# Three homes for the modulation's weights, other load order, statistics of later tiles ahead of VectorE's wait, buffers cleared by GpSimd

### What does this kernel compute?

```python
mod = silu(cond) @ w_mod + b_mod                     # (128, 6 * 288), per layer
sh_msa, sc_msa, g_msa, sh_mlp, sc_mlp, g_mlp = split(mod, 6)
xn = ln(x) * (1 + sc_msa[:, None]) + sh_msa[:, None]
q, k, v = heads(xn @ w_qkv + b_qkv)                  # layer 0: q, k = ln(q, g_q), ln(k, g_k)
o = softmax(q @ k.T * 18 ** -0.5) @ v
x = x + g_msa[:, None] * (o @ w_proj + b_proj)
xn2 = ln(x) * (1 + sc_mlp[:, None]) + sh_mlp[:, None]
x = x + g_mlp[:, None] * (gelu(xn2 @ w1 + b1) @ w2 + b2)
```

### What was edited?

1. The prologue keeps three homes for the modulation's weights, so half 2 is loaded without a wait, behind half 1 and ahead of the first piece of `x`, and half 3 waits for half 0 alone. ScalarE and VectorE take up the halves 2 and 3 earlier in their order. Of the low parts of the halves 2 and 3, GpSimd computes the first chunk and VectorE the second one; the low part of the output projection's weights goes from VectorE to GpSimd.
2. The statistics of piece 1 leave the prologue. In the attention of layer 0, step 0 computes those of the pieces 1 and 2, step i (1 to 5) those of piece i + 2, now in front of `normalised`.
3. The `vals` buffers of both layers are cleared and set by GpSimd, not by VectorE. ScalarE writes its constant rows in its first `split_x`, and its wait for all clearing at the head of a layer is replaced by waits in front of the first `values`, `queries_up` and `keys_up`; PE waits for the one PSUM bank that VectorE clears.

The diff, with a line of "..." where unchanged lines are left out:

```diff
@@ -274,7 +274,7 @@
-    HM = 3 * C
+    HM, HOMES = 3 * C, 3
     STACK = BIAS + 2
@@ -285,9 +285,9 @@
         s_hi, s_lo, s_rest = k.sb("s_hi", [P, 2, P], F32R), k.sb("s_lo", [P, 2, P], F32R), k.sb("s_rest", [P, P], F32R)
-        m_hi, m_rest, m_rest_raw = [k.sb(f"m_hi{u}", [P, 2, HM], F32R) for u in range(2)], [k.sb(f"m_rest{u}", [P, HM], F32R) for u in range(2)], [
-            k.sb(f"m_rest_raw{u}", [P, HM]) for u in range(2)]
-        m_lo, m_raw = zip(*(k.split(f"m_lo{u}", [P, 2, HM]) for u in range(2)))
+        m_hi, m_rest, m_rest_raw = [k.sb(f"m_hi{u}", [P, 2, HM], F32R) for u in range(HOMES)], [k.sb(f"m_rest{u}", [P, HM], F32R) for u in range(HOMES)], [
+            k.sb(f"m_rest_raw{u}", [P, HM]) for u in range(HOMES)]
+        m_lo, m_raw = zip(*(k.split(f"m_lo{u}", [P, 2, HM]) for u in range(HOMES)))
         rest_raw, o_raw, o_rest_raw = k.sb("rest_raw", [P, 2 * QKVH]), aw["o_raw"], k.sb("o_rest_raw", [P, C])
@@ -320,12 +320,12 @@
                     l, cols = h // 2, slice(h % 2 * HM, (h % 2 + 1) * HM)
-                    if h >= 2:
-                        sp.wait_ge(part_done, 3 * (h - 1))
-                        sp.wait_ge(m_rest_done, h - 1)
+                    if h >= HOMES:
+                        sp.wait_ge(part_done, 3 * (h - HOMES + 1))
+                        sp.wait_ge(m_rest_done, h - HOMES + 1)
                     wm = w[f"mod_w{l}"]
-                    sp.dma_start(m_raw[h % 2][:, :, :], wm[0:2 * P, cols].rearrange("(c p) n -> p c n", c=2)).then_inc(m_in[h], 16)
-                    stacked(m_rest_raw[h % 2], wm[2 * P:C, cols], w[f"mod_b{l}"][:, cols], m_in[h])
+                    sp.dma_start(m_raw[h % HOMES][:, :, :], wm[0:2 * P, cols].rearrange("(c p) n -> p c n", c=2)).then_inc(m_in[h], 16)
+                    stacked(m_rest_raw[h % HOMES], wm[2 * P:C, cols], w[f"mod_b{l}"][:, cols], m_in[h])
@@ -334,12 +334,12 @@
                 modulation_half(1)
+                modulation_half(2)
                 x_piece(sp, w, res, first, 0)
+                modulation_half(3)
                 stacked(o_rest_raw, w["o_w0"][2 * P:C, :], w["o_b0"], o_in)
...
                 x_piece(sp, w, res, first, 1)
-                modulation_half(2)
-                modulation_half(3)
                 sp.wait_ge(g_zero, 1)
@@ -353,9 +353,9 @@
                     act.wait_ge(m_in[h], 80)
-                    if h >= 2:
-                        act.wait_ge(part_done, 3 * (h - 1))
-                    u = h % 2
+                    if h >= HOMES:
+                        act.wait_ge(part_done, 3 * (h - HOMES + 1))
+                    u = h % HOMES
                     for c in range(2):
@@ -408,25 +408,25 @@
                     act.activation(wqkv_hi[:, c, :], raw[:, c, :], ACT.Copy).then_inc(hi_done, 1)
+                modulation_high(2)
                 natural(SHIFT_MLP)
...
                 adapted(SCALE_MLP)
+                modulation_high(3)
+                for n in range(2):
+                    act.wait_ge(rows_done, n + 1)
+                    act.activation(rows_hi[:, n, :], rps[:, n, 0:QKVH], ACT.Copy).then_inc(rhi_done, 1)
                 act.wait_ge(o_in, 80)
...
                 act.activation(wo_rest[0:STACK, :], o_rest_raw[0:STACK, :], ACT.Copy).then_inc(ohi_done, 1)
-                modulation_high(2)
-                for n in range(2):
-                    act.wait_ge(rows_done, n + 1)
-                    act.activation(rows_hi[:, n, :], rps[:, n, 0:QKVH], ACT.Copy).then_inc(rhi_done, 1)
+                for n, (done, rows) in enumerate(((rhi_done, rows_hi), (rlo_done, rows_lo))):
+                    act.wait_ge(done, 2)
+                    act.dma_start(dram["qkv_rows0"][n], rows[:, :, :].rearrange("p a b -> p (a b)").bitcast(F32)).then_inc(first["rows_out"], 16)
                 natural(6 + SHIFT_MSA)
...
                 gate(6 + GATE_MSA)
-                for n, (done, rows) in enumerate(((rhi_done, rows_hi), (rlo_done, rows_lo))):
-                    act.wait_ge(done, 2)
-                    act.dma_start(dram["qkv_rows0"][n], rows[:, :, :].rearrange("p a b -> p (a b)").bitcast(F32)).then_inc(first["rows_out"], 16)
-                modulation_high(3)
                 adapted(6 + SHIFT_MSA)
@@ -440,12 +440,10 @@
                 def modulated(m):
-                    h, u = m // 3, m // 3 % 2
+                    h, u = m // 3, m // 3 % HOMES
                     pe.wait_ge(m_hi_done, 3 * (h + 1))
-                    if h == 0:
-                        pe.wait_ge(m_lo_done, 2)
-                    else:
-                        pe.wait_ge(m_lo_later, 2 * h)
+                    pe.wait_ge(m_lo_done, (2, 2, 3, 4)[h])
+                    wait(pe, m_lo_later, (0, 2, 3, 4)[h])
                     pe.wait_ge(m_rest_done, h + 1)
@@ -495,7 +493,11 @@
                     dve.wait_ge(m_hi_done, 3 * h + 3)
-                    low_bias(dve, m_rest[h % 2][2 * REST:STACK, :], m_rest_raw[h % 2][2 * REST:STACK, :], pick[2 * REST:STACK, :]).then_inc(m_rest_done, 1)
+                    low_bias(dve, m_rest[h % HOMES][2 * REST:STACK, :], m_rest_raw[h % HOMES][2 * REST:STACK, :], pick[2 * REST:STACK, :]).then_inc(m_rest_done, 1)
...
+                def second_chunk(h):
+                    u = h % HOMES
+                    dve.tensor_tensor(m_lo[u][:, 1, :], m_raw[u][:, 1, :], m_hi[u][:, 1, :], ALU.subtract).then_inc(m_lo_done, 1)
@@ -536,38 +538,40 @@
                     dve.tensor_tensor(wqkv_lo[:, c, :], raw[:, c, :], wqkv_hi[:, c, :], ALU.subtract).then_inc(lo_done, 1)
+                modulation_rest(2)
+                second_chunk(2)
                 piece_statistics(dve, res, first, 0)
-                modulation_rest(2)
                 for n in range(2):
...
                     dve.tensor_tensor(rows_lo[:, n, :], rps[:, n, 0:QKVH], rows_hi[:, n, :], ALU.subtract).then_inc(rlo_done, 1)
+                modulation_rest(3)
+                second_chunk(3)
                 dve.wait_ge(ohi_done, 2)
-                dve.tensor_tensor(wo_lo[:, :, :], o_raw[:, :, :], wo_hi[:, :, :], ALU.subtract)
                 low_bias(dve, wo_rest[2 * REST:STACK, :], o_rest_raw[2 * REST:STACK, :], pick[2 * REST:STACK, :])
-                piece_statistics(dve, res, first, 1)
-                modulation_rest(3)
                 dve.wait_ge(g_in, 128)
...
             def _(pool):
-                def modulation_low(h):
-                    for c in range(2):
+                def modulation_low(h, chunks):
+                    u = h % HOMES
+                    for c in range(chunks):
                         pool.wait_ge(m_hi_done, 3 * h + c + 1)
-                        pool.tensor_tensor(m_lo[h % 2][:, c, :], m_raw[h % 2][:, c, :], m_hi[h % 2][:, c, :], ALU.subtract).then_inc(m_lo_later, 1)
+                        pool.tensor_tensor(m_lo[u][:, c, :], m_raw[u][:, c, :], m_hi[u][:, c, :], ALU.subtract).then_inc(m_lo_later, 1)
...
                 pool.memset(res["mhalf"][:, :], -0.5).then_inc(first["rs_done"], 1)
-                modulation_low(1)
+                modulation_low(1, 2)
                 pool.wait_ge(rest_done, 1)
                 pool.tensor_copy(wqkv_rest[1][0:BIAS, :], wqkv_rest[0][0:BIAS, :])
-                modulation_low(2)
+                modulation_low(2, 1)
+                modulation_low(3, 1)
+                pool.wait_ge(ohi_done, 1)
+                pool.tensor_tensor(wo_lo[:, :, :], o_raw[:, :, :], wo_hi[:, :, :], ALU.subtract)
                 piece_factors(pool, res, first, 0)
-                modulation_low(3)
-                piece_factors(pool, res, first, 1)
@@ -621,7 +625,7 @@
         s = {n: k.sem(n) for n in (
-            "started", "zero", "init", "xn", "xT", "scaled", "xs", "xhi", "xlo", "qkv", "sq", "ss", "vh", "rr", "qraw", "qks", "vals",
+            "started", "zero", "cleared", "init", "xn", "xT", "scaled", "xs", "xhi", "xlo", "qkv", "sq", "ss", "vh", "rr", "qraw", "qks", "vals",
             "qTt", "kTt", "qTe", "kTe", "scoreA", "score", "mx", "sub", "exp", "prT1", "prT2", "prT1e", "prT2e", "pv", "rc", "o",
@@ -658,6 +662,10 @@
+        def later(i):
...
+            return () if not isinstance(i, int) or i > PIECES - 3 else (1, 2) if i == 0 else (i + 2,)
@@ -743,8 +751,14 @@
                     pool.memset(qks[u][:, :, :, HD:HS], 0.0).then_inc(s["init"], 1)
+                for v in vals:
+                    pool.memset(v[:, :, :, :, :], 0.0).then_inc(s["started"], 1)
                 pool.memset(three_halves[:, :], 1.5).then_inc(s["started"], 1)
-                pool.wait_ge(s["started"], 1)
+                pool.wait_ge(s["started"], TURN + 1)
+                for v in vals:
+                    for j in range(2):
+                        pool.memset(v[j * L:(j + 1) * L, :, :, j, HD:VW], 1.0).then_inc(s["init"], 1)
+                pool.wait_ge(s["init"], 2 + 2 * TURN)
@@ -807,8 +821,8 @@
                             factors(pool, res, s, i - 5)
-                    if normed and isinstance(i, int) and i < PIECES - 2:
```

(38 more changed lines are left out.)

### What did one profiled run look like?

The page is one execution under the profiler, slowest core; times in us unless marked ns, Lnnn a source line. Parts: engine busy times, 40 slices in busy tenths (PEclk is TensorE's granted clock), DMA queues, the critical chain, the costliest instruction groups (busy, mean ns, idle before and its releaser), DMA issues. The chain is left out here.

```text
span 2241.4 us, 68061 instructions
## 1 busy us (share of the span) xinstructions
PE 2135.4 (95%) x23773; PEld 1942.4 (87%) x23773; DVE 1648.5 (74%) x3617; ACT 1357.7 (61%) x3125; POOL 949.5 (42%) x1961
## 2 busy tenths in 40 slices
PE   4699999999999999999969999999999999999998
PEld 4579999999979988888867999999998899999997
DVE  6588888888886777777865777777776666666664
ACT  4488888888873434343328888888887433333431
POOL 3467776776753444444432333333332322232331
PEclk7699999999999999999989999999999999999999
DMA  7400000000010000000120000000000101111111
GB/s 229 142 13 21 17 20 18 20 18 20 21 32 11 22 22 21 16 16 21 45 64 7 21 16 18 17 17 18 16 19 18 38 22 43 42 42 42 42 35 40
DMA packets 63516, 74.08 MB, mean 33 GB/s; under 512 B 7136, under 2 KB 60264, under 8 KB 63412
## 3 DMA queue, kind: packets, MB, share of 16 engines
q1 hardware_dynamic: 62540, 71.22, 11.3%
q10 hardware_dynamic: 872, 1.48, 0.2%
HBM read 61.76 MB, written 10.91 MB: 32 GB/s over the span
## 5 line engine op out<-in xcount | busy, mean ns | idle before, releaser
L1241 ACT ACTIVATE l_hid<-at_qp,b 128x512 f32<-128x512 f32 x192 | 131.5, 685 | 382.7 <-PE at_qp L1437 382.7
L1007 DVE CAST l_h_hi<-l_hid 128x512 fp32r<-128x512 f32 x288 | 142.2, 494 | 250.6 <-ACT l_hid L1241 249.4
L208 POOL TENSOR_TENSOR rs<-ve,small 128x1 f32 (+1 forms) x192 | 129.2, 673 | 283.3 <-DVE ve L202 272.5
L1009 DVE TENSOR_TENSOR l_h_lo<-l_hid,l_h_hi 128x512 fp32r<-128x512 f32 x288 | 228.1, 792 | 9.9
L156 PE MATMUL at_qp<-wqkv_hi,l_x_hi 128*128 128x432 f32 x512 | 209.5, 409 | 12.2 <-ACT l_qk L1070 7.7
L767 POOL TENSOR_TENSOR l_x_lo<-l_xs,l_x_hi 128x256 fp32r<-128x256 f32 x128 | 93.3, 729 | 236.4 <-ACT l_x_rest L1048 236.4
L157 PE MATMUL at_qp<-wqkv_lo,l_x_hi 128*128 128x432 f32 x512 | 187.9, 367 | 0.0
L1336 PE MATMUL at_sp<-l_kT,l_qT 18*64 18x64 f32 x8192 | 178.1, 223 | 0.7 <-PE at_sp L1336 0.7
L1336 PEld LDWEIGHTS at_sp<-l_kT,l_qT 18*64 18x64 f32 x8192 | 142.7, 132 | 34.3 <-issue 27.4
L1450 PE MATMUL at_sp<-w_hi,l_h_lo 128*128 128x288 f32 x576 | 170.9, 297 | 0.0
L1448 PE MATMUL at_sp<-w_hi,l_h_hi 128*128 128x288 f32 x576 | 170.5, 296 | 0.0
(11 more groups left out here) (211 smaller groups left out, 6637.3 us busy)
## 6 DMA issues: line engine op xcount, KB each, us to landing
l_gate<-gate SPq DMA_DIRECT2D x256, 72.0 KB, 2.6
l_fgate<-gate SPq DMA_DIRECT2D x64, 288.0 KB, 4.2
x<-in_x SPq DMA_DIRECT2D x8, 1152.0 KB, 6.8
out_x<-x SPq DMA_DIRECT2D x16, 576.0 KB, 5.1
first_m_lo_raw<-in_mod_w SPq DMA_DIRECT2D x4, 864.0 KB
w_lo_raw<-in_fc_w SPq DMA_DIRECT2D x6, 432.0 KB, 6.0
w_lo_raw<-in_fc_w SPq DMA_DIRECT2D x4, 576.0 KB, 5.8
wqkv_rest<-qkv_rows SPq DMA_DIRECT2D x128, 6.8 KB
```

The costliest lines, as they stand in the source:

```text
L1009: dve.tensor_tensor(h_lo[:, m % 3, :], hid[:, m % 3, :], h_hi[:, m % 3, :], ALU.subtract).then_inc(f["hlo"], 1)
```

### What were the times without the change?

| what | value |
|---|---|
| time, median of 3 runs | 2242.56 us (2240.25 to 2243.08) |
| the profiled execution's own time | 2243.38 us |
| its span in the trace | 2241.4 us |
| PE / DVE / ACT / POOL busy | 95% / 74% / 61% / 42% of the span |
| PE busy, 0 to 60 us (sum of six stretches of 10 us) | 27.48 us |
| PE busy, 60 to 140 us (sum of eight stretches of 10 us) | 55.49 us |
| granted TensorE clock, 60 to 130 us, by stretches of 10 us | 0.52, 0.67, 0.67, 0.67, 0.67, 0.75, 0.66 of full speed |
| granted TensorE clock, 130 to 200 us | 1.00 |
| DMA share, 0 to 50 us, by stretches of 10 us | 0.79, 1.05, 0.84, 0.80, 0.67 |
| attention of layer 1: first instruction | 1165.66 us |

### Did it help?

Faster: a run takes 1.2% less time than it did.

The changed kernel takes 2213.56 us (median of 4 runs, 2211.30 to 2217.19), against 2241.40 us (2238.32 to 2243.08) for the kernel before beside it: a ratio of 0.9877, with a 95% interval of 0.9863 to 0.9891. The prediction was 2216 us, with 2209 to 2226 as its range.

What follows compares the result with a forecast made beforehand. PE was taken to bound the steady loop, so only prologue, layer heads and ramp could move: 12 + 6.5 + 9 = 27.5 us off 2242.6 gives 2215, plus 1 us contention: 2216 us, range 2209 to 2226.

Steps and rivals of the forecast that it cites:

- Nothing changes in the steady loop: Steady loop: PE is the bound and the change touches nothing there, so no time moves.
- The rival of a loop that runs slower by 0.6 us a tile: Layer 0's loop: entered in another engine phase, some 50 tiles each take 0.6 us longer, 2246 us; chance of slower 0.02.
- The prologue wins nearly all of TensorE's two waits, 5.13 + 7.13 us, so 12.: Prologue: PE's waits ahead of half 2 (5.13 us) and half 3 (7.13 us) nearly vanish, winning 12 us.
- a third home: Prologue: with a third home for weights, halves 2 and 3 arrive while PE still works on the one before.
- The heads win 3 + 3.5 us: Heads of both layers: first normalisation, 4.1 us behind the layer's start, starts within 1 us; wins 3 + 3.5 us.
- The ramp wins 2.5 us a step, 10.5 us over five steps, less 1.5 us in step 0.: Layer 0's ramp: statistics fit in the idle time before `normalised`; 10.5 us won, two pieces in step 0 cost 1.5, leaving 9.
- TensorE's transposes at their old time as the new bound: Ramp: PE's transposes, done at 92.24 us, become the bound, so a step wins 2.5 us, not 3.8.
- The contention term of 1 us: Whole kernel: 1 us added for contention between VectorE and GpSimd.

### Why was the prediction right, and which term was too small?

The prediction took three gains that add up along one path, 12 us in the prologue, 6.5 us at the heads of the two layers and 9 us in the ramp of layer 0, less 1 us for contention: 2216 us of 2242.6. The kernel took 2213.56 us, 27.8 us less than the 2241.40 us beside it. The ramp is the stretch of layer 0's first steps, and a step is the distance from VectorE's scaling of one tile of x to that of the next.

- **Main cause.** The largest part is the place of the statistics. With the seven pieces' statistics put behind the query and key normalisation again, and nothing else changed, the kernel took 2228.2 us, 14.6 us more, and in the traces the ramp from tile 0 to tile 7 took 78.38 instead of 63.63 us. The wait for GpSimd's inverse square roots and the 3.83 us of statistics stand one behind the other on VectorE in the old order (a step of 11.85 us) and overlap in the new one (8.5 to 10 us). With the prologue undone alone the kernel took 2223.7 us, 10.1 us more, and with the clearing undone alone 2220.4 us, 6.9 us more. The three, 31.6 us in all, exceed the 27.8 us of the medians by 3.8 us; each of the times has an interval of some 3.5 us to either side, which covers that.
- **"Nothing changes in the steady loop"** held. Between tile 7 of layer 0 and the start of layer 1 the traces differ by 1.1 us, and behind layer 1's head by 0.5 us. The rival of a loop that runs slower by 0.6 us a tile, 2246 us, did not come about.
- **"The prologue wins nearly all of TensorE's two waits, 5.13 + 7.13 us, so 12."** In the traces the attention begins 12.6 us earlier, 0.8 us of that by a first half that was loaded sooner (TensorE's first modulation matmul at 13.41 instead of 14.21 us) and not by the change. Undone alone, it is worth 10.1 us. The waits are gone, but 2.16 us of a new wait for ScalarE stand between the halves 2 and 3. The reason given, a third home, was less than half of it: with two homes and all orders kept the kernel took 2217.6 us, only 4.1 us more (close to the noise), since half 2 then still arrived in time and only half 3 was late (ScalarE waited 5.08 us for its load). The prologue's end also varies by itself: in the traces of four kernels with the same prologue code the attention began at 46.53, 46.76, 46.81 and 50.09 us.
- **"The heads win 3 + 3.5 us"** held: 3.3 us and 3.9 us in the traces. ScalarE's first normalisation no longer waits for 3.6 us of clearing. GpSimd's clearing ends at 50.97 us and delays its first low part of x, for which TensorE then waits 0.17 us.
- **"The ramp wins 2.5 us a step, 10.5 us over five steps, less 1.5 us in step 0."** This is the term that was mis-sized. The step with two pieces cost 1.3 us, as predicted. The six steps from tile 1 to tile 7 won 2.75, 2.70, 3.34, 3.38, 2.33 and 0.25 us, 14.75 us in all, and the first five of them 14.5 us where 10.5 were forecast. The estimate took TensorE's transposes at their old time as the new bound, and they stood at their old time because the granted clock was 0.67, that is, at the lower of its two levels for most of the stretch. In the changed kernel it was 0.83 to 0.93 from 60 to 100 us. The projection ahead of the scaling of tile 4 took from 99.01 to 104.60 us before and from 78.99 to 82.04 us after, up to the transposes behind it. With that, the bound that was forecast held in part only. TensorE's transposes ended the steps to the tiles 2 and 3 (VectorE waited 0.54 and 1.56 us for them); in the steps to the tiles 4, 5 and 6 VectorE waited neither ahead of the normalisation nor ahead of the scaling, so its own work, statistics included, was the bound. A kernel without any statistics in the ramp showed the other side: with the clock at 0.66 its steps to the tiles 3 and 4 were 10.3 us long, bound by TensorE, though VectorE had 3.5 us less work in each. Over the step from tile 3 to tile 4 the granted clock was 0.67 in four kernels of the new order (prologue undone, two homes, low parts wholly on GpSimd, no statistics), and they needed 10.3 us, with and without statistics; it was 1.00 in the changed one and the one with the clearing back on VectorE, and they needed 8.52 us.
- **The contention term of 1 us** was a guess, and the place is the prologue: VectorE's two subtractions of the query weights took 4.73 us beside GpSimd's work, 2.73 us in the kernel before. TensorE waited 0.20 us for them in the changed kernel's trace. With the low parts of the halves 2 and 3 wholly on GpSimd they took 6.70 us, and TensorE waited 2.43 us. The Trainium skill, page "SBUF — State Buffer", section "Who interferes with whom", says that a VectorE instruction with two SBUF inputs contends with a GpSimd instruction that reads SBUF. The rows agree: VectorE's 6.70 us end 0.9 us behind GpSimd's subtraction. The statistics, with one input, stayed at 2.96 to 2.98 us in the prologues of all these traces.

So the total came close partly by luck, because misses cancelled: the prologue was put 2 us too high by what undoing it costs, the ramp 4 to 6 us too low, and part of the ramp's surplus hung on when the clock rose. What the moved statistics still cost is small: with those of the seven later pieces left out the kernel took 2210.1 us, 3.5 us less, a difference that is not clear of the noise.

How much of the ramp is the order and how much the clock that rose sooner can be read for one step, from tile 3 to tile 4. The old order needs 11.86 us at a granted clock of 0.58 and 11.85 us at 0.71, so there the clock costs nothing. The new order needs 10.31 us at 0.67 and 8.52 us at 1.00. Of the 3.34 us won, about 1.55 us are thus the order alone, and 1.79 us came only with the higher clock, which the new order can use. Over the whole ramp less hangs on it: the traces whose clock was low in that step gained 0.5 us back in later ones (64.86 and 64.90 us from tile 0 to tile 7 against 63.63), so some 1.3 us depend on when the clock rises. What stays open is the same split for the other steps, in which the changed kernel's clock was between its levels (0.79 and 0.81 in the steps to the tiles 2 and 3), and why the clock rose at different times with the same code.

### What carries over to other kernels?

Look for an engine that waits early in a step and then does work that nothing in the step needs: with that work put ahead of the wait, 3.83 us of statistics a step then cost about 0.5 us (3.5 us for seven pieces, a difference within the noise). Before a buffer is added, ask which load really arrives late: here a changed order of loads and work brought about 6 of the prologue's 10 us, and the buffer about 4, with some 3.5 us of noise on each time. When a chain on other engines gets shorter, read TensorE's durations in that stretch together with the granted clock, since the old time of its work isn't a firm bound on the new step.

### What did the runs show of the hardware that was not expected?

- With the old order, where VectorE's chain is the bound, most steps take 11.81 to 11.86 us, with granted clocks between 0.58 and 0.71 over a step; in the new order the same steps take 8.5 to 10.3 us. Executions with the same code in the ramp differ there: the step from tile 3 to tile 4 took 8.52 us where the granted clock was 1.00 over it, all at the upper of its two levels (2.4 GHz), and 10.3 us where it was 0.67, in part at the lower one (1.2 GHz). In the changed kernel's own four runs the longer time goes with the lower mean clock: 2211.3 us at 0.984, 2211.8 at 0.985, 2215.3 at 0.982, 2217.2 at 0.981.
- GpSimd clears the value buffers about as fast as VectorE: four memsets of 128x608 took 2.25 us on GpSimd and 2.49 us on VectorE. The small ones of 64x16 took longer there, 1.35 us for eight against 1.07 us.
